# A Mamba scan with its states in four quarters of the partitions instead of two halves

**Profile.** How to read it: one execution, slowest core, us unless ns; L and a number is a source line. 1 busy time by engine, 2 the same in 40 slices (tenths; PEclk the granted TensorE clock), 3 DMA queues, 4 the chain that set the end, 5 groups by cost and what they waited for, 6 DMA issues and landing times.

```text
span 212.0 us, 2472 instructions; the slowest of 8 cores (207.7 to 212.1 us)
## 1 busy us (share of the span) xinstructions
PE 176.5 (83%) x798; PEld 104.5 (49%) x798; DVE 168.2 (79%) x316; ACT 117.0 (55%) x240; POOL 97.7 (46%) x62
## 2 busy tenths in 40 slices
PE   7589896679679975769889939997889899999970
PEld 6432452353134322143175724434553679999960
DVE  2283855999579989999999999999948793454684
ACT  2066637994795289784980528101249422453584
POOL 1040005669996947929599940714024980000000
PEclk9999998568888886767888875788888888889996
DMA  6900299998004064999800000099300000000003
GB/s 89 247 20 0 64 226 176 233 213 191 4 0 111 0 130 126 250 235 269 352 5 3 0 0 2 0 338 325 133 0 0 0 0 3 0 2 3 0 0 99
DMA packets 7564, 20.40 MB, mean 96 GB/s; under 512 B 960, under 2 KB 3520, under 8 KB 6656
## 3 DMA queue, kind: packets, MB, share of 16 engines
q1 hardware_dynamic: 7552, 20.25, 37.1%
HBM read 15.40 MB, written 0.66 MB: 76 GB/s over the span
## 4 chain that ended last, share of the span: by engine, by line
PE 26%; DVE 21%; POOL 19%; DMA 12%; SPq 7%; ACT 7%; issue 6%; DVEq 0%; POOLq 0%; ACTq 0%
POOL states L1131 11%; PE banks L1580 8%; DMA dup<-dd 7%; POOL states L1140 7%; DVE banks L1217 5%; DVE states L1217 5%; DVE states L1226 4%; SPq L1415 4%; PE banks L1592 4%; DMA dup<-in_conv_w 4%; PE banks L1601 3%; SPq L1422 3%; PE banks L670 3%; PE banks L374 2%; POOL hs L1769 1%
## 5 line engine op out<-in xcount | busy, mean ns | idle before, releaser
L1131 POOL TENSOR_TENSOR states<-b_dup,dup 128x1024 f32<-128x1024 f32 x19 | 44.5, 2358 | 20.5 <-DMA dup<-dd 18.2
L1140 POOL TENSOR_TENSOR states<-states,c_dup 128x1024 f32<-128x1024 f32 x15 | 35.5, 2372 | 25.5 <-DVE states L1217 21.9
L752 PE MATMUL banks<-states,fold 128*64 128x512 f32 x128 | 39.7, 752 | 4.1 <-DVE states L1226 4.1
L945 ACT ACTIVATE banks<-dup,conv_pack 128x512 f32<-128x512 f32 x40 | 25.5, 679 | 15.0 <-DVE states L1226 5.4
L1217 DVE TENSOR_TENSOR_SCAN states<-banks,states 128x1024 f32<-128x1024 f32 x10 | 22.6, 2273 | 2.2 <-ACT banks L945 2.2
L1217 DVE TENSOR_TENSOR_SCAN banks<-banks,states 128x1024 f32<-128x1024 f32 x10 | 22.7, 2280 | 0.8 <-ACT banks L945 0.8
L752 PEld LDWEIGHTS banks<-states,fold 128*64 128x64 f32 x128 | 9.3, 161 | 27.2 <-issue 17.4
L1226 DVE TENSOR_TENSOR states<-banks,c_dup 128x1024 f32<-128x1024 f32 x17 | 20.3, 1210 | 0.2
L1217 DVE TENSOR_TENSOR_SCAN banks<-states,banks 128x1024 f32<-128x1024 f32 x7 | 15.9, 2277 | 0.0
L1706 DVE TENSOR_TENSOR hx<-gl,banks 128x256 f32<-128x256 f32 x16 | 6.7, 421 | 11.2 <-ACT gl L1664 8.4
L945 ACT ACTIVATE states<-dup,conv_pack 128x512 f32<-128x512 f32 x24 | 15.5, 726 | 0.0
(11 more groups left out here) (177 smaller groups left out, 328.9 us busy)
## 6 DMA issues: line engine op xcount, KB each, us to landing
dup<-dd SPq DMA_DIRECT2D x16, 256.0 KB, 9.2
c_dup<-bc_rows SPq DMA_DIRECT2D x8, 512.0 KB, 12.0
b_dup<-bc_rows SPq DMA_DIRECT2D x10, 256.0 KB, 6.0
dup<-in_wuT SPq DMA_DIRECT2D x1, 2048.0 KB, 8.6
c_dup<-in_wgT SPq DMA_DIRECT2D x1, 2048.0 KB, 10.1
dup<-in_wdT SPq DMA_DIRECT2D x1, 2048.0 KB, 14.5
X<-in_x SPq DMA_DIRECT2D x2, 256.0 KB, 5.7
dup<-in_delta_pack SPq DMA_DIRECT2D x1, 512.0 KB, 6.3
```

Source lines behind the costliest of these rows:

```text
L752: last = nc.tensor.matmul(yp[64 * i:64 * i + 64, :], fold[:], states[:, (2 * step + i) % RING, s, :], start=False, stop=(q == 3 and s == S ...
L945: ins = nc.scalar.activation(factors[:, s, :], dup[:, par, 0, h, g, :], ACT.Exp, scale=decay[:, col:col + 1])
L1131: nc.gpsimd.tensor_tensor(states[:, i % RING], b_dup[:, par, s0:s0 + SPI, :], dup[:, par, 1, h, g, :].unsqueeze(1).broadcast_to([P, SPI, N ...
L1140: nc.gpsimd.tensor_tensor(states[:, i % RING], states[:, i % RING], c_dup[:, par, s0:s0 + SPI, :], ALU.mult).then_inc(hc_pool, 1)
```

**Starting point.**

| what | value |
|---|---|
| time, median of 3 runs | 213.88 us (213.37 to 216.48) |
| profiled execution, span of its slowest core | 212.0 us |
| spans of the cores | 207.7 to 212.1 us |
| mean granted TensorE clock of the cores | 0.814 to 0.939 of full speed |
| busy TensorE matmul / VectorE / ScalarE / GpSimd | 176.5 / 168.2 / 117.0 / 97.7 us |
| bytes moved by DMA, per core | 20.40 MB |
| `dup<-dd` | 16 transfers of 256 KB |
| `b_dup<-bc_rows`, `c_dup<-bc_rows` | 10 of 256 KB, 8 of 512 KB |

**Task.**

```python
# attention part (a Mamba block), then a mixture of experts; both with layernorm before and after and a residual
def _mamba_forward(x, ...):                       # x: 4 sequences x 256 tokens x 128 on each core
    u, x_gate = jnp.split(x @ in_proj_w, 2, axis=-1)               # 256 channels each
    u = jax.nn.silu(conv over 3 tokens of u + conv_b)
    delta, b, c = jnp.split(u @ x_proj_w, [256, 256 + 16], axis=-1)
    delta = jax.nn.softplus(delta @ dt_proj_w + dt_proj_b)
    a = -jnp.exp(A_log)                                            # 256 channels x 16 states
    def step(h, inp):                                              # over the 256 tokens
        h = jnp.exp(d_t[:, :, None] * a) * h + d_t[:, :, None] * b_t[:, None, :] * u_t[:, :, None]
        y_t = jnp.einsum('bds,bs->bd', h, c_t)                     # the sum over the 16 states
        return (h, y_t)
    ...
    y = (ys + u * D_param) * jax.nn.silu(x_gate)
    return y @ out_proj_w
x = x + _layernorm(mamba(_layernorm(x)))
x = x + _layernorm(experts(_layernorm(x)))        # 16 experts, the best 32 tokens of a sequence each, and a shared one
```

**Patch.** The partitions hold 32 channels x 4 states (`QUAD` = 32, `PARTS` = 4) where they held 64 x 2. An item is now two groups of 32 channels with one slab of 4 states, and no longer one group of 64 channels with two slabs of 2; items, their sizes, their number and the engines that take them stay. The sum over states writes four column tiles of 32 where it wrote two of 64. `dd` is first stored to DRAM (`dd_rows`) and then read back, once for each group of 32 channels, into all four quarters; one copy of `dup` serves both pairs, so the second pair's channels wait (`read`) until the first pair's items have read theirs. `prod2` has room of its own. b and c rows are broadcast to 32 partitions each, so there are half as many slabs.

```diff
-        dup = sb("dup", [P, 2, 2, H2, 2, N])
-        c_dup = sb("c_dup", [P, 2, NSP, N])
+        dup = sb("dup", [P, H2, 2, NG // H2, N])
+        c_dup = sb("c_dup", [P, 2, NS, N])
+        prod2 = sb("prod2", [P, CH, NG, PARTS, QUAD])
...
-        fold = sb("fold", [P, 64])
+        fold = sb("fold", [P, QUAD])
...
-                for s in range(SPI):
-                    for i in range(2):
-                        last = nc.tensor.matmul(yp[64 * i:64 * i + 64, :], fold[:], states[:, (2 * step + i) % RING, s, :],
-                                                start=False, stop=(q == 3 and s == SPI - 1), skip_group_check=True)
+                for i in range(2):
+                    for g in range(SPI):
+                        to = QUAD * (SPI * i + g)
+                        last = nc.tensor.matmul(yp[to:to + QUAD, :], fold[:], states[:, (2 * step + i) % RING, g, :],
+                                                start=False, stop=(q == 3), skip_group_check=True)
...
-                nc.gpsimd.tensor_tensor(states[:, i % RING], b_dup[:, par, s0:s0 + SPI, :],
-                                        dup[:, par, 1, h, g, :].unsqueeze(1).broadcast_to([P, SPI, N]),
+                nc.gpsimd.tensor_tensor(states[:, i % RING], b_dup[:, par, slab, :].unsqueeze(1).broadcast_to([P, SPI, N]),
+                                        dup[:, h, 1, SPI * j:SPI * j + SPI, :],
                                         ALU.mult).then_inc(dbu_ready, 1)
...
+            def read(n, h):
+
+                last = ITEMS // H2 * (h + 1) - 1
+                sp.wait_ge(first_inputs, 1)
+                sp.wait_ge(dbu_ready, pool_b(n, last))
+                sp.wait_ge(da_ready, ITEMS * n + last + 1)
+
             def spread(m, par, uses):
...
                 def broadcast(dst, first, states, arrived):
                     count = states.stop - states.start
-                    for sh in range(2):
-                        sp.dma_start(dst[64 * sh:64 * sh + 64, states],
-                                     rows[first + sh, states].unsqueeze(0).broadcast_to([64, count, N])
-                                     ).then_inc(arrived, 16)
+                    sp.dma_start(dst[:, states], rows[first:first + PARTS, states].unsqueeze(1).broadcast_to(
+                        [PARTS, QUAD, count, N])).then_inc(arrived, 16)
 
                 def channels(h):
-                    for g in range(2):
-                        for sh in range(2):
-                            sp.dma_start(dup[64 * sh:64 * sh + 64, par, :, h, g, :],
-                                         dd[64 * g:64 * g + 64, :, h]).then_inc(dup_in[par][h][g], 16)
+                    sp.dma_start(dd_rows[m, h], dd[:, :, h]).then_inc(dd_out[m][h], 16)
+                    sp.wait_ge(dd_out[m][h], 16)
+                    for g in range(NG // H2):
+                        sp.dma_start(dup[:, h, :, g, :], dd_rows[m, h, QUAD * g:QUAD * g + QUAD].unsqueeze(0).broadcast_to(
+                            [PARTS, QUAD, 2, N])).then_inc(dup_in[m][h][g // SPI], 16)
...
                 if m == 0:
                     sp.wait_ge(first_ready, 1)
                 else:
                     sp.wait_ge(du_ready, m)
+                    read(m - 1, 0)
                 channels(0)
...
                 if m == 0:
                     sp.wait_ge(first_ready, H2)
+                else:
+                    read(m - 1, 1)
                 channels(1)
```

More of the change, by code:

```diff
@@ L255, with __init__ @@
 class Search:
-    def __init__(self, top, nc, k, cn, front, banks, ident, room):
+    def __init__(self, top, nc, k, cn, front, banks, ident, room, XG):
         def sb(name, shape, dt=F32):
@@ L268, in __init__ @@
         self.ROUNDS = self.CAP // 8
-        rest, XG, idx_x, ib, hot = parts_of(room, 2 * S, B * SLOTS, self.PAIRS * SLOTS // 2, B * SLOTS // 2,
-                                            B * self.HALVES * SLOTS // 2)
+        rest, idx_x, ib, hot = parts_of(room, 2 * S, self.PAIRS * SLOTS // 2, B * SLOTS // 2,
+                                        B * self.HALVES * SLOTS // 2)
         self.rest = rest.rearrange("p (k s) -> p k s", k=2)
@@ L391, in build @@
     H2 = DI // P
-    NG = DI // 64
-    NSP = 8
+    NG = DI // QUAD
+    PARTS = P // QUAD
+    NS = 16 // PARTS
     PAIRS = B // 2
@@ L404, in build @@
     bc_rows = nc.dram_tensor("bc_rows", (2, 32, N), F32, kind="Internal").ap()
+    dd_rows = nc.dram_tensor("dd_rows", (2, H2, P, 2, N), F32, kind="Internal").ap()
     with ExitStack() as top:
@@ L424, in build @@
         }
-        b_dup = sb("b_dup", [P, 2, NSP - SPI, N])
+        b_dup = sb("b_dup", [P, 2, NS, N])
         banks = top.enter_context(nc.psum_tensor("banks", [P, 8, N], F32))
-        k = dict(B=B, S=S, DM=DM, TILES=TILES, DI=DI, H2=H2, NG=NG, NSP=NSP, PAIRS=PAIRS, N=N,
+        k = dict(B=B, S=S, DM=DM, TILES=TILES, DI=DI, H2=H2, NG=NG, NS=NS, PARTS=PARTS, PAIRS=PAIRS, N=N,
                  CH=CH, STEPS=STEPS, ITEMS=ITEMS, SPI=SPI, E=E, F=F)
@@ L434, in build, with mamba @@
         front = Front(top, nc, k, X, ident, eps, cn, banks, ffn_w, less)
-        search = Search(top, nc, k, cn, front, banks, ident, b_dup[:].rearrange("p k s n -> p (k s n)"))
+        search = Search(top, nc, k, cn, front, banks, ident, b_dup[:].rearrange("p k s n -> p (k s n)"),
+                        c_dup[:, 0].rearrange("p s n -> p (s n)"))
         block = top.enter_context(nc.Block())
-        mamba(nc, top, block, a, X, ident, eps, cn, front, search, banks, dup, b_dup, c_dup, ffn_w, x_v, bc_rows, k)
+        mamba(nc, top, block, a, X, ident, eps, cn, front, search, banks, dup, b_dup, c_dup, prod2, ffn_w, x_v, bc_rows, dd_rows, k)
         experts(nc, top, block, X, eps, cn, front, search, banks, ffn_w, out_v, k)
-def mamba(nc, top, block, a, X, ident, eps, consts, front, search, banks, dup, b_dup, c_dup, ffn_w, x_v, bc_rows, k):
+def mamba(nc, top, block, a, X, ident, eps, consts, front, search, banks, dup, b_dup, c_dup, prod2, ffn_w, x_v, bc_rows, dd_rows, k):
     B, S, DM, TILES, DI, H2, NG = (k[n] for n in ("B", "S", "DM", "TILES", "DI", "H2", "NG"))
-    NSP, PAIRS, N, CH, STEPS, ITEMS, SPI = (
-        k[n] for n in ("NSP", "PAIRS", "N", "CH", "STEPS", "ITEMS", "SPI"))
+    NS, PARTS, PAIRS, N, CH, STEPS, ITEMS, SPI = (
+        k[n] for n in ("NS", "PARTS", "PAIRS", "N", "CH", "STEPS", "ITEMS", "SPI"))
     RING = 8
@@ L463, in mamba @@
         late_pack = sb("late_pack", [P, a["late_pack"].shape[1]])
-        w_u, conv_b, dt_b, decay, dskip = parts_of(conv_pack, DI, H2, H2, NG * NSP, H2)
+        w_u, conv_b, dt_b, decay, dskip = parts_of(conv_pack, DI, H2, H2, NG * NS, H2)
         w_z, w_bc, w_out = parts_of(late_pack, DI, 2 * 2 * 16, 2 * DM)
@@ L481, in mamba @@
         bcf = sb("bcf", [32, N])
-        prod = sb("prod", [P, CH, SPI, NG, 2, 64])
-        b_col, b_col2 = (sb(n, [P, CH, 2, SPI]) for n in ("b_col", "b_col2"))
+        prod = sb("prod", [P, CH, NG, PARTS, QUAD])
+        b_col = sb("b_col", [P, CH, PARTS, NS])
         states = sb("states", [P, RING, SPI, N])
@@ L487, in mamba @@
         yp, mp = banks[:, 3 * SPI], banks[:, 3 * SPI + 1]
-        prod2 = c_dup[:, 0].rearrange("p s n -> p (s n)").rearrange("p (c s g k d) -> p c s g k d", c=CH, s=SPI, g=NG, k=2)
-        xh = dup[:, 1, 0].rearrange("p h g (c d) -> p (h g) c d", d=DM)
-        delta_pack = dup[:, 1, 1, 0].rearrange("p g n -> p (g n)")
+        xh = dup[:, 1, 0].rearrange("p g (c d) -> p g c d", d=DM)
+        delta_pack = dup[:, 1, 1, 0:2].rearrange("p g n -> p (g n)")
         w_xdT, w_dt = (v.rearrange("p (k n) -> p k n", k=2) for v in parts_of(delta_pack, 2 * DI, 2 * DI))
-        conv_rows = dup[:, 1, 1, 1].rearrange("p g n -> p (g n)")[:, 0:3 * DI].rearrange("p (k n) -> p k n", k=3)
+        conv_rows = dup[:, 1, 1, 2:4].rearrange("p g n -> p (g n)")[:, 0:3 * DI].rearrange("p (k n) -> p k n", k=3)
         tp = da[:, 0]
@@ L566, in mamba @@
         du_ready = sem("du_ready")
+        dd_out = [[sem(f"dd_out{i}{h}") for h in range(H2)] for i in range(2)]
         rows_out = [sem(f"rows_out{i}") for i in range(2)]
@@ L584, in place @@
             return LEAD + AHEAD.index(stage)
-        GROUPS_OF = ((4, 6, 0, 2), (6, 4, 0, 2))
-        BY_PE = NSP - SPI
+        SLABS_OF = ((2, 3, 0, 1), (3, 2, 0, 1))
+        BY_PE = NS - 1
         def item(i):
-            return i // 8, GROUPS_OF[i // 8][i % 8 // 2], i % 2
-        BY_PE_OF = ((BY_PE,), (BY_PE, 2))
-        ON_PE_OF = tuple(tuple(i for i in range(ITEMS) if item(i)[1] in groups) for groups in BY_PE_OF)
+            return i // 8, SLABS_OF[i // 8][i % 8 // 2], i % 2
+        BY_PE_OF = ((BY_PE,), (BY_PE, 1))
+        ON_PE_OF = tuple(tuple(i for i in range(ITEMS) if item(i)[1] in slabs) for slabs in BY_PE_OF)
         ON_POOL_OF = ((0, 2, 4, 5, 6, 8, 12), (0, 2, 4, 5, 6, 8, 12, 13))
@@ L622, in pool_b @@
             return ITEMS * n + max(i, 1 - n) - upto(ON_PE_OF, n, i)
-        B_PARTS = (slice(4, BY_PE), slice(0, 2), slice(2, 4))
```

(116 more changed lines are left out.)

8 lines of the change are left out of this document (4 added, 4 removed).

**After the run.** The kernel now needs 37.6% more time.

The changed kernel takes 294.26 us (median of 4 runs, 292.45 to 295.75) where the kernel before takes 213.62 us on the same chip: 1.376 times as long, 95% interval 1.363 to 1.389. In some executions, of whatever kernel, the cores of one die show a lower granted clock than the others and the time is some per cent longer; ratios, and the time of the kernel before that stands beside the experiments, are taken from the other executions, of which the kernel with every broadcast in four transfers had none, so its times are upper bounds. The profiled execution spans 290.7 us, against 212.0 and 212.1 in the views of before.

A forecast was written before the change was run, and what follows sets the result against it. The prediction took VectorE to bound the kernel from first scan to last. 5.5 us late, less 1.5, less about 0.8, made 3.2 us more: 217.1 us, 8 times in 10 between 212.5 and 221.0.

The forecast's parts named there:

- the rate: Reading the channels back from DRAM: 2 MB at some 230 GB/s, taking 9 us.
- the next step: Channel copies for the second pair: issued early enough that a few us of slack cover them.
- The sum: Total of the forecast: 5.5 us late, less 1.5, less about 0.8, giving 3.2 us more.
- The start: VectorE's wait for the first channels: store 4 us, reading from about 29.5, there at about 40.5, 4.5 us late.
- The second half: Second half of the channels, on which ScalarE waits: at about 60 us, some 6 late, holding back later decays.
- The sum over states: TensorE step in four column tiles, not two: about 1.2 us for 2.33, say 1.5 us back overall.
- The clock behind the scans: After the scans, a calmer TensorE may get a better clock: an estimated 0.5 to 1 us back.
- The way through DRAM: Rival cause: storing and reading back twice the channel bytes is slow in itself; experiments stay above 280 us; no chance given.
- the single copy of the channels: Rival cause: one copy of dup makes the second pair wait; experiments stay above 280 us; no chance given.

**Why the prediction was wrong.**

**The main cause.** The changed kernel is 38% slower (294.26 us against 213.62) because its broadcasts run on 4 of the 16 DMA engines. The source of every broadcast was written as 4 quarters x 32 partitions; while such transfers run, the profile shows a DMA share of 0.26 at 100 GB/s, with 4 or 5 packets in flight, where the kernel before had 1.02 to 1.07 at about 230, with 15 to 20. Putting the 32 first instead, by numbering the partitions as channel x state, with the same number of transfers, the same bytes and the same waits, brought the share to 1.02 at 286 GB/s and the time to 220.5 us. That is 73.8 us less, and in ratios to the kernel before on the same chip 1.038 in place of 1.376. That layout also moves the channels in runs of 4 KB and not of 2; with the layout and the 2 KB runs of the change kept, and every broadcast cut into four transfers of one quarter each, the kernel took 229 to 238 us, so it is the leading 4 and not the length of the runs. In the opposite direction, joining two halves of the broadcasts of c in the kernel before, which makes their source begin with 2, gave a share of 0.13 and 268.33 us, some 55 us more. The Trainium skill states the rule under "DMA: Bandwidth & Descriptors", section "Why a DMA increments its semaphore by 16 and not by 1": the number of engines is the largest one up to 16 that divides the slowest dimension, other than 1, of both access patterns. The traces agree with it at 4 (0.26) and at 2 (0.13).

**The step that failed** was the rate. I said that the 2 MB of channels come back "at some 230 GB/s, as fast as the moved bytes get here", and took over a rate that the trace shows for transfers whose source begins with 64 rows. (As a top rate it was wrong as well: a load of weights in the kernel before moves 347 GB/s from 100 to 107 us.) The new access pattern was in the diff, `[PARTS, QUAD, ...]` with `PARTS` = 4, and I never asked what a change of shape does to the rate. At 100 GB/s the 2 MB need 21 us in place of my 9; from the first issue of the read-back (32.46 us) to VectorE's first input (57.70 us) it was 25.2, and the later copies of channels, b and c were slow in the same way. With that the next step fell too, that for the second pair a few us of slack cover the copies: it holds with 32 first, and not at 100 GB/s.

**Where the 78.6 us of the profiled span arose.** The same instruction in three traces, start in us. "Delta u of the second pair" is the multiplication after which SyncE sends that pair's channels; the "last gate" is the multiplication by silu(x_gate) that ends the scans.

| | before | after | after, 32 first |
|---|---|---|---|
| first scan | 37.24 | 58.84 | 43.54 |
| delta u of the second pair | 73.71 | 120.26 | 80.56 |
| last gate, end of the scans | 145.99 | 226.49 | 153.24 |
| end of the span | 212.1 | 290.7 | 217.5 |

The loss is 21.6 us at the first scan, 25.0 more until delta u, 33.9 more until the last gate, and 1.9 come back behind it. In each part engines stood still for a read-back of channels: GpSimd waited 76.2 us for `dup<-dd_rows`, six times, where it had waited 18.2 us for `dup<-dd`.

**What was right in direction, and its size.** With all 16 engines at work the loss has the places that I had described, but not the size: 220.5 us beside a kernel before of 212.89 on the chip of the experiments, 7.6 us or 3.8% more, where I forecast 3.2 us more. That 220.5 lies inside the forecast range says little, as it is another kernel. The sum had gaps of its own: 29.5 plus 9 is 38.5 and not 40.5, and no row stands behind those 2 us; and 5.5 us late stands in the total where 4.5 was derived for the start, with nothing that says why the second half adds 1.

- The start. I forecast 4.5 us late; with 32 first it is 6.3 us (first scan 43.54 for 37.24). The store of 512 KB took 5.6 us from its issue to the next one (25.31 to 30.92 us), not 4, though with every broadcast cut in four it took 3.7 and in the changed kernel 6.2; the read-back then ran faster than the 230 GB/s I took, at 286.
- The second half. I forecast it at about 60 us, 6 us late, and about 1 us more lost by it. ScalarE passed it at 59.59 us, 5.6 later than before, and nothing was lost beyond the late start.
- The sum over states. I forecast a step of 1.2 us for 2.33; it takes 1.07 at the full clock and 1.94 at half of it. The 2.33 was at a clock of 0.81; at 1.00, on another core of the kernel before, it took 1.94, so at one clock the tiles bring it from 1.94 to 1.07. The busy time of those matmuls fell from 39.7 us (33.3 on that other core) to 24.1 (20.9 with 32 first). The Trainium skill, "TensorEngine Tiling (Array Packing)", section "When to Use Tiling", gives four column tiles for 32 columns and two for 64, and the trace agrees in direction, with 1.8 times the speed for twice the tiles. I counted 1.5 us back for it. From the first scan to the last gate the kernel with 32 first takes 109.7 us and the kernel before 108.75, so nothing came back: VectorE sets the pace, and its busy time from 43 to 150 us is 103.67 us in the one and 103.68 in the other. (0.86 us of the longer stretch are the strided writes of that layout, 4.06 us for 3.20.)
- The clock behind the scans. I forecast 0.8 us back. From the last gate to the end the changed kernel takes 64.2 us on every core, at a mean granted clock of 0.92 to 0.95, and the kernel before 66.1 us on the core in the table, at 0.85. But two other cores of that same execution of the kernel before, granted 0.96 there, took 62.5. So the 1.9 us back come from the clock of the core that is compared, and that the change gives a better clock is not shown: on the chip of the experiments the cores of the kernel before had a mean of 0.91 to 0.96 and those of the kernel with 32 first 0.83 to 0.88.

**The rivals.** The way through DRAM was not the main cause: with 16 engines it is part of the 220.5 us. With every broadcast cut in four, taking the round trip away gave 223.82 us for 236.0 (229.26 in its fastest run). Both times of the kernel through DRAM are upper bounds, so the size of the gain is open; the traces show some 4 us of it at the start. Both kernels issue four times as many broadcasts as the change does. Nor was the single copy of the channels: it was kept in the kernel of 220.5 us, which loses nothing between the first scan and the last gate but one microsecond. Neither of the two was tried by itself on the changed kernel as it is: there the doubled bytes of the channels also go over 4 engines, and how much of the 78.6 us is theirs stays open.

**What to carry to other kernels.**

When a change rewrites a transfer, read the sizes of its leading dimensions, on both sides, before its bytes: a leading 4 in the source of a broadcast confined it here to 4 of 16 engines, and that cost 74 us of 294. In a profile, a DMA share that stands at about a quarter or an eighth (0.26, 0.13) while somebody waits for a transfer points to few engines, not few bytes; order the dimensions so that the large one comes first (32 and 64 kept all 16 busy here). Nearly halving a step of one engine (1.94 to 1.07 us of matmul) brings nothing while another engine, here VectorE, has no gaps to close.

**What the runs showed of the hardware.**

- A quarter of the engines did not mean a quarter of the rate. 100 GB/s on 4 engines and 54 on 2 are 25 to 27 GB/s each, against 14.5 GB/s each at 232 GB/s on 16 in the kernel before (copies within SBUF and broadcasts from DRAM) and 18 at 286 (reads from DRAM, 32 first). A count of engines alone would have made it four times slower; it was 2.3 to 2.9 times. A packet of 2 KB took 85 ns on average with four or five in flight (changed kernel, 44 to 56 us) and 118 ns with 15 to 18 (32 first, 36 to 42 us). It is no fixed price of many engines: a load of weights moved 347 GB/s at a share of 0.87, which is 25 GB/s for each busy one. What sets it is not shown.
- A transfer on few engines holds up the issuing of others. In the kernel before, with c on 2 engines, SyncE needed 26.10 us for four copies that it issued in 2.82 us otherwise, and single issues in the changed kernel took up to 7.66 us, where they took 0.5 to 1.4 us with 32 first. What was to be sent next, like the store of the second half of the channels, could not even start.
- While the engines waited for channels, TensorE was idle and its granted clock stood at 0.50, 1.2 GHz (44 to 57 us and 85 to 90 us of the changed kernel). A step of the sum took 1.07 us at a clock of 1.00, 2.4 GHz (at 70.62 us), and 1.94 at 0.50 (at 129.15 us).
